# Two graph layers: the stores of running sums begun by SyncE instead of ScalarE

### What does this kernel compute?

```python
# layer 0: 4 heads of 32, edge features e added to keys and values
kj = k[src] + e
alpha = einsum('ehc,ehc->eh', q[dst], kj) * scale
expa = exp(alpha - segment_max(alpha, dst)[dst])
alpha = expa / (segment_sum(expa, dst)[dst] + 1e-16)
out = segment_sum((v[src] + e) * alpha[..., None], dst)
...
# layer 1: one head of 256, rows are x itself
scores = sum(q[dst] * k[src], axis=-1) * scale + edge_weight * we + be
exp_s = exp(scores - segment_max(scores, dst)[dst])
attn = exp_s / maximum(segment_sum(exp_s, dst)[dst], 1e-12)
out = segment_sum(v[src] * attn[:, None], dst)
```

### Which lines change?

SyncE begins the stores. In step `st` of a chunk it first loads ahead, then relays pair `st`, then begins the stores of the sums of step `st - 2` of the chunk before; at step 1 it begins those left over from the last two steps of the chunk two before. The waits of a store are the same as on ScalarE, whose stores are taken out.

```diff
+                def store(c, st):
+                    g, b = CH * c + st, st % 2
+                    after(sp, s["acc"], g + 1)
+                    after(sp, s["stored"][b], 16 * (CH // 2 * c + st // 2))
+                    sp.dma_start(window(L.acc_d, g), acc[st % ACCS][:, 0:L.AW]).then_inc(s["stored"][b], 16)
+
+                def store_sums(c, st, sums):
+
+                    if sums and st == 1 and c > 1:
+                        for r in L.summed[CH - 2] + L.summed[CH - 1]:
+                            store(c - 2, r)
+                    if sums and st >= 2:
+                        for r in L.summed[st - 2]:
+                            store(c - 1, r)
+
                 def emit(c, par, scores, sums):
                     if not scores:
+                        for st in range(CH):
+                            store_sums(c, st, sums)
+                        for r in L.summed[CH - 2] + L.summed[CH - 1]:
+                            store(c - 1, r)
                         return
...
                         tell_landed(CH * c + st)
+                        store_sums(c, st, sums)
...
-                def store(c, st):
-                    g, b = CH * c + st, st % 2
-                    after(act, s["acc"], g + 1)
-                    after(act, s["stored"][b], 16 * (CH // 2 * c + st // 2))
-                    act.dma_start(window(L.acc_d, g), acc[st % ACCS][:, 0:L.AW]).then_inc(s["stored"][b], 16)
-
...
-                        if not (isinstance(past, int) and past == 0):
-                            for r in L.summed[CH - 2] + L.summed[CH - 1]:
-                                store(past - 1, r)
...
-                        for r in L.summed[st - 2] if sums else ():
-                            store(past, r)
-                    if not scores:
-                        for r in L.summed[CH - 2] + L.summed[CH - 1]:
-                            store(past, r)
```

### What did one profiled run look like?

The page is one execution under the profiler, slowest core; times in us unless marked ns, Lnnn a source line. Parts: engine busy times, 40 slices in busy tenths (PEclk is TensorE's granted clock), DMA queues, the critical chain, the costliest instruction groups (busy, mean ns, idle before and its releaser), DMA issues.

```text
span 5098.2 us, 105844 instructions
## 1 busy us (share of the span) xinstructions
PE 3820.9 (75%) x23291; PEld 3129.2 (61%) x23291; DVE 3805.1 (75%) x12902; ACT 3003.1 (59%) x6997; POOL 3303.9 (65%) x3637
## 2 busy tenths in 40 slices
PE   7677677766777767776767887877887787788898
PEld 4566566655666556664546666666666666666787
DVE  4888888888888888886646666667666666666688
ACT  1676677666677667663336656656655665566332
POOL 2776676776776767752367677777766676665355
PEclk9899988888898888888989989999989899989999
DMA  7777777777777777763468888888888888887222
GB/s 224 212 205 202 202 209 202 205 207 199 204 204 205 205 204 202 205 183 92 118 183 227 218 226 222 223 227 224 223 219 221 220 220 222 212 222 201 69 79 68
DMA packets 774180, 996.11 MB, mean 195 GB/s; under 512 B 189568, under 2 KB 559488, under 8 KB 773552
## 3 DMA queue, kind: packets, MB, share of 16 engines
q10 hardware_dynamic: 394272, 443.81, 32.4%
q0 software_dynamic: 150224, 410.39, 30.4%
q1 hardware_dynamic: 229056, 135.14, 9.9%
HBM read 862.98 MB, written 125.90 MB: 194 GB/s over the span
## 4 chain that ended last, share of the span: by engine, by line
DMA 21%; PE 16%; ACT 16%; ACTq 15%; issue 12%; DVE 12%; DVEq 4%; POOL 3%; POOLq 1%; SPq 0%
DMA acc_d<-acc 17%; PE ps L1377 15%; ACT oh L750 9%; ACTq L827 4%; ACT place L738 4%; ACTq L730 3%; ACTq L725 3%; DVE rows L1009 2%; POOL rows L637 2%; DMA dst_row<-in_dst_row 2%; ACTq L796 1%; DVE score L1021 1%; ACT place L743 1%; DVE acc L1174 1%; ACTq L773 1%
## 5 line engine op out<-in xcount | busy, mean ns | idle before, releaser
L637 POOL DMA_INDIRECT rows<-kv_d,src_all x1564 | 1532.8, 980 | 721.7 <-issue 460.8
L637 POOL DMA_INDIRECT rows<-x_d,src_all x1564 | 1483.4, 948 | 631.5 <-issue 427.7
L1377 PE MATMUL ps<-place 128*128 128x256 bf16 (+2 forms) x10560 | 1300.6, 272 | 148.4 <-ACT place L743 71.6
L1377 PEld LDWEIGHTS ps<-place 128*128 128x128 bf16 (+1 forms) x10560 | 1147.2, 139 | 373.2 <-issue 88.5
L1377 PE MATMUL ps<-rows,oh 128*128 x3520 | 928.0, 415 | 140.1 <-issue 131.9
L750 ACT ACTIVATE oh<-iota_row,rel 128x128 f32<-128x128 f32 x2640 | 833.5, 388 | 191.6 <-issue 78.6
L738 ACT ACTIVATE place<-dst_row,node_tab 128x512 f32<-128x512 int32 (+1 forms) x880 | 614.1, 709 | 430.4 <-DMA acc_d<-acc 267.5
L1033 DVE SCALAR_TENSOR_TENSOR prod<-rows,ps 128x256 f32<-128x256 f32 x1760 | 637.4, 418 | 302.6 <-PE ps L1377 204.2
L1377 PEld LDWEIGHTS ps<-rows,oh 128*128 128x128 f32 x3520 | 690.2, 204 | 246.5 <-issue 147.8
L743 ACT ACTIVATE place<-place,ones 128x512 f32<-128x512 f32 (+1 forms) x880 | 635.2, 722 | 175.2 <-issue 118.3
L1377 PE MATMUL ps<-msg,oh 128*128 128x132 f32 x3520 | 503.9, 289 | 227.6 <-DVE msg L1149 124.3
(11 more groups left out here) (217 smaller groups left out, 4078.0 us busy)
## 6 DMA issues: line engine op xcount, KB each, us to landing
dst_row<-in_dst_row ACTq DMA_DIRECT2D x880, 256.0 KB
place<-q_d ACTq DMA_DIRECT2D x440, 192.8 KB
acc_d<-acc ACTq DMA_DIRECT2D x440, 128.5 KB
ea<-in_ea SPq DMA_DIRECT2D x440, 128.0 KB
acc_d<-acc ACTq DMA_DIRECT2D x440, 66.0 KB
place<-q_d ACTq DMA_DIRECT2D x440, 64.0 KB
rows<-kv_d,src_all POOLq DMA_INDIRECT x1564
rows<-x_d,src_all POOLq DMA_INDIRECT x1564
```

The source lines that it names most:

```text
L637: pool.indirect_dma_start(out=L.rows[:, t % SLOTS, j, 0:D], out_offset=None, in_=L.table, in_offset=bass.IndirectOffsetOnAxis(ap=src_all[: ...
L1377: return pe.matmul(out_, lhsT=lhsT, rhs=rhs, start=first, stop=last)
```

### How long did it take before?

| what | value |
|---|---|
| median of 3 runs | 5102.02 us |
| the profiled execution | 5099.96 us, span 5098.2 us |
| TensorE, VectorE, ScalarE, GpSimd busy | 75%, 75%, 59%, 65% |
| mean granted clock of TensorE | 0.905 |
| share of the chain that ended last: `acc_d<-acc` | 17% |
| stores `acc_d<-acc` | 880, median 2.2 us from issue to landing |
| SyncE waits for landed rows at line 495 | 1698.2 us (layer 1), 275.3 us (layer 0) |
| SyncE waits at line 481 for a query product | 641.4 us |

### What happened to the run time?

New time over old: 1.0032, so close to no change.

The changed kernel took 5115.53 us (median of 17 runs, 5102.46 to 5131.81), the kernel before 5099.45 us in the same comparison (18 runs). The ratio is 1.0032, 95% interval 1.0022 to 1.0042: slower by about 16 us, where 150 us faster was forecast. The profiled execution has a span of 5113.8 us; TensorE's mean granted clock was 0.900, after 0.905.

A forecast was written before the change was run, and what follows sets the result against it. No engine was taken as the bound by itself: chunks have a steady part in step and a turn waiting for stores. 5102 - 170 - 40 + 60 gave about 4950 us, range 4850 to 5070 us.

The forecast's parts named there:

- the late relay in layer 0: Layer 0, SyncE: relay of pair st+1 stands behind VectorE's sums; estimated 1 us a chunk, about 60 us for the layer.
- the way to the other side: Layer 0: late relay stops VectorE some 4 us a chunk, layer 1 returns only part; about 5180 us; slower: 0.13.
- the waits that go: Turn of each chunk, both layers: waits for stores of running sums, 243 us on VectorE, 268 us on ScalarE before placements.
- the credit for them: Both layers: 170 us for VectorE's waits, nearly all on the path; 40 us for ScalarE's, mostly overlapping VectorE's scan.
- a step to spare: Layer 1, SyncE: the relay behind VectorE's sums of step st-1 still leaves a whole step to spare.
- this cap: Layer 1, GpSimd: gathers take 1,483 us and 428 us of issue, a cap some way below that layer's present time.

### Why was the prediction wrong?

**The main cause.** The change took a wait for landed stores off VectorE and ScalarE and put a wait for VectorE's sums on SyncE, ahead of duties that VectorE and TensorE depend on in layer 0. There SyncE gets only 1.4 us, the score and the product (0.69 and 0.68 us), between the end of a sum and VectorE's need for the next rows. At two steps of a chunk it also read 12 values of tables into registers in this gap: 3.47 us from the index load to the feature load, 0.51 us without the reads. Of this the reads themselves are 0.82 us and the range checks of eight of the values about 2.0 us. At one of the two steps VectorE stood for it, once a chunk: 54 such waits make up about 198 us of the wait for the relay. VectorE's wait for the relay rose from 11.7 us to 257.8 us and layer 0 from 2157.5 to 2258.0 us. With the table reads alone moved ahead of the wait for the sum, the kernel was faster than before by 1.94% (0.9788 to 0.9824), where the change as made is slower by 0.32%. The same move of the reads in the kernel before, where ScalarE begins the stores, gave 0.9998 (0.9984 to 1.0012). So the reads, with their range checks, cost time only because they stood behind the new wait, and they are the main part of the loss: 2.26%, about 115 us.

**The step that failed.** The sum took the late relay in layer 0 for 1 us a chunk, 60 us in all. The trace after shows 257.8 us over 55 chunks, 4.7 us a chunk, and the table reads alone cost about 115 us of the kernel's time. The mechanism was named, its size was wrong: the 1 us was made up of one or two stores, an index load and an edge load, and the table reads were put at nothing. The busy rows and the timeline leave them out, but they could be read before the change: 1028.98 to 1032.47 us on SyncE, 3.49 us between an index load and a feature load, and in that gap the rows of the source line that reads tables. The prediction did name the way to the other side, a relay some 4 us a chunk late, and gave it a chance of 0.13; its size for the wait was right. Its time of 5180 us was too high: layer 0 lost 100 us and layer 1 gained 74 us.

**A page that bears on it.** The Trainium skill, "Runtime: NRT & Kernel Launch", section "Instruction fetch mechanics", gives about 200 ns per register for a load of registers, even for many at once; it speaks of the loads that the runtime puts ahead of a kernel, from HBM. An estimate by that page for 12 values would be 2.4 us. This trace doesn't agree for reads out of on-chip memory: 8 values took 0.53 us and 4 values 0.30 us, and the measurement decides. That the gap grew by 3.47 - 0.51 = 2.96 us is mostly the range checks.

**What was right: the waits that go.** The prediction had VectorE and ScalarE freed of their waits for landed stores. VectorE's fell from 243.4 to 12.2 us and ScalarE's before placements from 267.5 us to none. With SyncE's stores in layer 1 alone, the kernel was faster by 1.19% (0.9855 to 0.9907), about 61 us.

**What was too large: the credit for them.** The sum credited 210 us for both layers. With SyncE's table reads ahead of the wait for the sum the whole change gave 1.94%, 99 us. VectorE still stood 111.7 us for the relay in layer 0 there, so how much of the missing 111 us is credit that was never there and how much is the rest of the late relay isn't shown. In layer 1, where the relay has a step to spare, the layer fell by only 74 us, from 2118.7 to 2044.4 us. There GpSimd took over: its four gathers a step follow each other every 1.25 us, so 391 steps take 1,955 us, and its waits for VectorE's products (114.9 us before, from 2800 to 4700 us) fell to 5.8 us. Of the chain of work that ended last, the gathers hold 35.5% in that stretch, where the stores `acc_d<-acc` held 25.9% before. VectorE's wait for SyncE's relay rose there too, from 13.9 to 188.6 us in the same stretch; this is mostly the gathers arriving late, as a run with a quarter of them left out shows: 6.5 us of the wait were left, and the layer took 1977.2 us, 49 to 67 us less by the reference taken. The prediction saw this cap, but took nothing off for it.

**A theory of the study that fell short.** Relaying ahead of the stores in layer 0 took the relay wait away (19.2 us left), yet gave back only 47 us: TensorE then stood 136.1 us for edge features, whose loads were still behind the stores. It isn't the relay alone that was late, but everything in SyncE's order behind the wait. What remains open is how the rest of the relay's lateness (111.7 us with the reads moved, from 200 to 2200 us) divides between the reads, which even there ended 0.6 us after the sum in the median, the stores' issues, and the loads of indices and features. A kernel with cheaper reads, for one without the range checks, wasn't tried.

### What carries over to other kernels?

Moving work with a wait to an engine that looks idle is free only if nothing behind it in that engine's order is due soon: compare the time between the event waited for and the next thing asked of that engine with all that it must do in between. Register reads of tables and the range checks on the values count in no busy row and stand in no timeline. They show as a gap between two issues of that engine, and under the source line that makes them. Put them ahead of the wait, and see first whether the range checks, the larger part here, are needed. Of a wait that falls away, count no more than the next engine in line leaves, here GpSimd with its 1.25 us a gather.

### What did the runs show of the hardware that was not expected?

Reading 12 table values into SyncE's registers, with the range checks of 8 of them, took some 3 us. From the index load to the feature load SyncE needed 3.47 us with them and 0.51 us without, and 3.49 us at the same place before the change. The reads are the small part: 0.53 us for 8 values and 0.30 us for 4. A range check takes one `FUSED_REGOPS` of 147 ns and one `SEQ_ASSERT` of 18 ns, and the eight take about 2.0 us, 0.25 us a value.
